# Head of a fused attention and mixture-of-experts kernel: unread products on TensorE, x in two transfers, a copy moved to VectorE

**Profile.** The page is one execution under the profiler, slowest core; times in us unless marked ns, Lnnn a source line. Parts: engine busy times, 40 slices in busy tenths (PEclk is TensorE's granted clock), DMA queues, the critical chain, the costliest instruction groups (busy, mean ns, idle before and its releaser), DMA issues. The chain is left out here.

```text
span 702.0 us, 28294 instructions
## 1 busy us (share of the span) xinstructions
PE 662.5 (94%) x12054; PEld 465.5 (66%) x12054; DVE 412.1 (59%) x1139; ACT 373.6 (53%) x674; POOL 114.8 (16%) x160
## 2 busy tenths in 40 slices
PE   2999999999999999999999999999999999999995
PEld 2656656687566666876676768766766767767764
DVE  4186844765768457657783666578736646632244
ACT  4456565544465755445757554367565348345431
POOL 7400010140000102300001032000100230405460
PEclk9999999999999999999999999999999999999998
DMA  9485352522043525211525342223443602223217
GB/s 254 78 265 114 93 150 50 169 52 54 14 112 93 152 55 172 57 41 25 150 60 136 85 149 61 59 46 80 122 122 65 192 23 95 78 97 125 96 53 246
DMA packets 88100, 72.69 MB, mean 104 GB/s; under 512 B 9222, under 2 KB 81708, under 8 KB 87852
## 3 DMA queue, kind: packets, MB, share of 16 engines
q1 hardware_dynamic: 85676, 66.10, 36.1%
q0 software_dynamic: 2304, 4.81, 2.1%
HBM read 27.88 MB, written 25.31 MB: 76 GB/s over the span
## 5 line engine op out<-in xcount | busy, mean ns | idle before, releaser
L729 ACT COPY hidden<-work 128x512 f32<-128x512 f32 x120 | 69.7, 584 | 66.6 <-PE work L1251 44.0
L1251 PE MATMUL work<-w_qkv,xn_turned 128*128 128x512 f32 x192 | 94.9, 612 | 0.9 <-DVE x_sb L1042 0.9
L1258 PE MATMUL work<-xn_cur,w_qkv 128*128 128x512 f32 x160 | 82.7, 625 | 4.3 <-ACT xn_turned L756 3.7
L729 ACT COPY keys<-work 128x512 f32<-128x512 f32 x96 | 51.5, 588 | 38.0 <-PE work L1291 38.0
L921 DVE TENSOR_TENSOR s_masked<-ps_so,mask_quad 128x512 f32<-128x512 f32 x48 | 33.0, 688 | 59.5 <-PE ps_so L1125 59.2
L1302 PE MATMUL work<-w_out,att_t 128*128 128x128 f32 x512 | 64.8, 281 | 1.2 <-issue 1.2
L1499 ACT ACTIVATE hidden<-ps_h,cols 128x512 f32<-128x512 f32 x56 | 37.9, 688 | 49.4 <-PE ps_h L1696 47.9
L1171 PEld LDWEIGHTS ps_so<-p_t,vals 64*64 64x64 f32 x3072 | 49.7, 135 | 20.1 <-issue 19.1
L1302 PEld LDWEIGHTS work<-w_out,att_t 128*128 128x128 f32 x512 | 59.3, 192 | 5.6 <-issue 4.5
L1125 PEld LDWEIGHTS ps_so<-keys,q_cols 64*32 64x32 f32 x3072 | 45.7, 108 | 23.5 <-issue 23.0
L1291 PE MATMUL work<-r_t,hidden 64*64 64x128 f32 x1536 | 54.2, 276 | 2.3 <-ACT known_cols L729 1.2
(11 more groups left out here) (265 smaller groups left out, 1086.2 us busy)
## 6 DMA issues: line engine op xcount, KB each, us to landing
vals<-hidden SPq DMA_DIRECT2D x192, 64.0 KB
sorted_values<-known_cols SPq DMA_DIRECT2D x48, 256.0 KB, 4.2
vals<-sorted_values SPq DMA_DIRECT2D x24, 512.0 KB, 5.0
vals<-hidden SPq DMA_DIRECT2D x48, 80.0 KB
disp<-keys SPq DMA_DIRECT2D x1, 2112.0 KB, 8.8
xe_all<-disp SPq DMA_DIRECT2D x8, 264.0 KB, 4.4
x_sb<-in_x_dram SPq DMA_DIRECT2D x4, 512.0 KB, 6.5
moe<-keys SPq DMA_DIRECT2D x1, 2048.0 KB, 15.3
```

The costliest lines, as they stand in the source:

```text
L729: nc.scalar.copy(dst, src).then_inc(work_act, 1)
L1251: nc.tensor.matmul(free_bank(step).rearrange("p (a e) -> p a e", a=2), xn_turned[:, t * P:t * P + P], view(w_qkv, 0, P, 1024 + c * 256, [[ ...
L1258: nc.tensor.matmul(free_bank(step, *xt(c, n)), w_qkv[:, o:o + P], xn_cur[:, part * 512:part * 512 + 512], start=True, stop=True).then_inc( ...
```

**Timings so far.**

- median of 3 runs: 702.85 us
- profiled execution, its own time: 703.98 us
- its span: 702.0 us
- TensorE matmul busy: 662.5 us (94%)
- VectorE busy: 412.1 us (59%)
- ScalarE busy: 373.6 us (53%)
- mean granted TensorE clock: 0.993
- first of the sixteen transfers `vals<-hidden` issued: 21.83 us
- `x_sb<-in_x_dram`, 512 KB, shortest time to landing: 4.3 us

**Computes.**

```python
def _layernorm(x, axis=-1, eps=1e-05):
    m = jnp.mean(x, axis=axis, keepdims=True)
    v = jnp.var(x, axis=axis, keepdims=True)
    return (x - m) / jnp.sqrt(v + eps)

q = _merge_heads(x @ w_q, h)
k, v = jnp.split(x @ w_kv, 2, axis=-1)
...
feats = jnp.concatenate([bq.sum(2), bk.sum(2)], axis=-1)      # bucket sums of q and k, 12 heads
R = jax.nn.relu(jnp.einsum('bud,bdv->buv', feats, W))
R = jax.nn.softmax(R, axis=-1)
bk_r = jnp.einsum('buv,bvtd->butd', R, bk)
bv_r = jnp.einsum('buv,bvtd->butd', R, bv)
...
x = x + _L0_attn_ref(_layernorm(x, axis=-1), ...)
x = x + _L0_ffn_ref(_layernorm(x, axis=-1), ...)
```

**Modification.** Three edits in the head. x of the first turn comes in two transfers of four tiles with a semaphore each, and the statistics wait for each half. ScalarE makes the turned columns alone; VectorE copies the plain ones out of the turned ones in SBUF, and then makes the bucket sums. TensorE runs 26 products of the identity with itself before the transposes, and 3 behind them, into a PSUM region that nothing reads before it is written again.

```diff
+    x_half_loaded = [sem(f"x_half_loaded{i}") for i in range(2)]
...
+    xn_copied = sem("xn_copied")
...
-        load_x(0)
+        for half in range(2):
+            rows = slice(half * PART // 2, (half + 1) * PART // 2)
+            sp.dma_start(xg[:, rows, :], xd[:, rows, :]).then_inc(x_half_loaded[half], 16)
...
             src = work[:, n * 512:n * 512 + 512]
-            nc.scalar.copy(xn_cur[:, n * 512:n * 512 + 512], src)
             nc.scalar.copy(view(xn_turned, 0, P, 64 * n, [[P, W], [1, 64]]), src.rearrange("p (u t) -> p t u", t=W)).then_inc(xt_done, 1)
...
-            dve.wait_ge(x_loaded[0], 16)
-            layer_norm_stats(nc, link, lambda t: xg[:, t, :], bn, ln_small, PART, 1e-5, var_ready, WIDE_LN)
+            def arrived(t):
+                if t % (PART // 2) == 0:
+                    dve.wait_ge(x_half_loaded[t // (PART // 2)], 16)
+                return xg[:, t, :]
+
+            layer_norm_stats(nc, link, arrived, bn, ln_small, PART, 1e-5, var_ready, WIDE_LN)
...
         normalise_first()
-        dve.wait_ge(xt_done, 2)
+        for n in range(2):
+            dve.wait_ge(xt_done, n + 1)
+            nc.vector.tensor_copy(xn_cur[:, n * 512:n * 512 + 512].rearrange("p (u t) -> p t u", t=W),
+                                  view(xn_turned, 0, P, 64 * n, [[P, W], [1, 64]])).then_inc(xn_copied, 1)
+        dve.wait_ge(xn_copied, 2)
         bucket_sums()
...
+        def keep_awake(n):
+
+            for _ in range(n):
+                nc.tensor.matmul(ps_so[:, 0:P], ident[:, :], ident[:, :], start=True, stop=True)
...
         pe.wait_ge(ident_ready, 1)
+        keep_awake(26)
         for n in range(2):
             transposed(n)
+        keep_awake(3)
         pe.wait_ge(w_qkv_loaded, 32)
         pe.wait_ge(xt_done, 2)
```

**Estimate beforehand.** TensorE, 94% busy, was taken to bound the kernel; 3.0 us (clock), 1.0 (copies) and 0.2 (split x) gave 4.2 at feats, less 0.2 for transfers: 4.0 us saved, 698.9 us, range 696.8 to 701.6.

**Effect.** The edit cost 4.4% of the run time.

The changed kernel takes 732.35 us (median of 6 runs, 729.48 to 737.8) where the kernel before takes 702.22 us in the same comparison (6 runs, 700.58 to 704.55): a ratio of 1.0444, 95% interval 1.0407 to 1.0482. It is 30 us slower.

A forecast was written before the change was run, and what follows sets the result against it.

The forecast's parts named there:

- Taking the head for all that the change touches: Whole span: TensorE bounds it and engine orders are fixed, so head time carries through unless transfers take it back; 4.0 us.
- The strongest adverse case: Head: clock stays low in the 26 unread products, which end near 12.7 us, delaying transposes 1.5 us; 703.5 us, no separate chance.
- The clock's rise in the head: Head, TensorE: 26 unread products raise the clock from 1.2 to 2.4 GHz before the transposes; v takes about 3.5 us, 3.0 saved.
- ScalarE's two copies fewer: Head, ScalarE: two copies instead of four and faster transposes make the turned columns ready near 13.5 us; 1.0 us saved.
- x in halves: Head, statistics: the second half of x lands hardly earlier than all of x did; 0.2 us saved.
- the forecast for feats: Head, at feats: clock, copies and split x together bring 4.2 us.
- What the transfers give back: Values' sixteen transfers: start only some 1.5 us earlier, the waiting ScalarE copy moves from 38.40 to about 37; 0.2 us lost.

The follow-up runs named there:

- the shifted kernel: The kernel before plus 29 narrow unread products (32 by 8 elements) ahead of the transposes: 734.14 us beside 704.31, ratio 1.0404.

**Why the prediction was wrong: where TensorE's instruction blocks end.**

**The forecast was 698.9 us, 4 us faster; the kernel took 732.35 us, 30 us slower.** The main cause is not what the three edits do in the head. It is that the change puts 115 instruction records more ahead of TensorE's loop. TensorE's instructions are brought in blocks of 256 records, and the shift put block ends inside its densest stretches of small products, where it then waited 2 to 3 us for the next block, once or more in each turn, and its clock fell near most of these waits. With 29 unread products of 32 by 8 elements added to the kernel before, in idle time, and nothing else changed, it took 734.14 us beside 704.31: the whole loss. With the changed kernel's shift filled up to 255 records, almost a whole block, the loss was gone: 702.02 us beside the same 704.31.

**Taking the head for all that the change touches: this is the step that failed.** The argument was that each engine's order is fixed, so time won in the head carries through the loop. The order did carry through; the time did not. The waits of TensorE for its own instructions stood in no term of the forecast, and instructions added in the head change where they fall: 21.7 us of such waits in the scores and values, against 4.0 before. The strongest adverse case that was named, a clock that does not rise and 703.5 us, was another mechanism and 29 us short.

**How the 30 us are made up.** In the two profiled executions (spans 734.0 and 702.0 us) take the way from the first exponential, an activation of ScalarE in the first turn, to the end. TensorE stood idle 19.0 us longer on it (43.0 against 24.0 us); in the scores and values 17.7 us more than before were waits for issue (21.7 against 4.0). The same 11,806 matmul records kept it busy 16.0 us longer (652.1 against 636.1); half of the busy time at the lower clock, (33.3 - 3.4) / 2 = 14.9 us, accounts for most of that, as an estimate. Together 35.0 us; the head's lead of 2.95 us at the first exponential comes off, and the spans differ by 32.0. The second part goes with the first. In the changed kernel TensorE stood idle for 2.33 us until 135.0 us and for 1.24 us from 136.1 us, and from 136.3 to 146.5 us the granted clock was 0.50, the level of 1.2 GHz. Before, the same stretch had only the 1.24 us, and the clock stayed at 1.00. The Trainium skill, "TensorE: Matmul & The Clock Gate", Part 1, says that idleness of the array halves its clock and activity restores it; the trace agrees at this place. A wait of 2.91 us that ended at 584.88 us had no lower clock near it, and why some have and some have not stays open.

**Why a block end costs there and not elsewhere.** In the changed kernel one block holds the end of a turn's values and scores and was gone through in 3.07 us (129.61 to 132.68 us); the next one started to come only at 132.5 us. In the kernel before, the ends of the blocks cut that same dense stretch in two, and a block there lasted over 5 us. Where it too had a block of 3.09 us (100.17 to 103.26 us), the next one started to come 1.7 us after it was begun, and TensorE waited 0.92 us. With the two transfers of mixed values that SyncE issues around this place in each turn cut to an eighth, the kernel with the 29 narrow products took 722.08 us instead of 734.14, and the waits at this place fell from 2.3, 2.4 and 2.7 us to 0.9, 1.2 and 1.3 us: transfers of data under way delay the blocks, but that is some 10 us of the 30, going by the ratios to the kernel before (1.0404 and 1.0262). What makes the fetch of a block start soon in one place (0.8 us after the block before was begun, at 118.62 us) and late in another (2.9 us) is open; it was not tried.

**The clock's rise in the head: right.** The forecast read the values' products, 408 ns a record for half the columns of k's, as TensorE at 1.2 GHz. With the unread products started at 1.62 us the values' products took 3.69 us, not 6.53, and 3.5 had been forecast. The 26 unread products ended at 10.03 us, forecast near 10. The granted clock of 1.00 that the forecast met in the slow stretch was no measurement: the trace's first record of the clock, at the full level, begins at 20.36 us before and at 6.55 us after the change, and ahead of it the views print 1.00.

**ScalarE's two copies fewer, and x in halves: right in kind, x undersized.** The turned columns were to be ready near 13.5 us; the second copy ended at 12.53. The statistics began at 4.03 instead of 5.10 us, so splitting x brought 1.1 us and not the 0.2 counted. The values' products started 1.9 us earlier (12.67 against 14.59), which leaves 0.85 us for the copies, near the 1.0 counted. k began 4.8 us earlier; the forecast for feats was 4.2, measured 4.77 (16.29 against 21.06).

**What the transfers give back: mis-sized.** SyncE's other issues were to let the values' transfers start 1.5 us earlier. One transfer more in its queue and longer issues behind it pushed them: its last issue ahead of them went from 19.55 to 20.87 us, the first of the sixteen from 21.83 to 21.42, 0.4 us earlier, and the copy that waits for them stood at 38.43 instead of 38.40 us, where about 37 had been forecast. Of the 4.77 us of lead at feats 2.95 were left at the first exponential: 1.8 us went there, where 0.2 had been forecast.

**What the change is worth with the blocks in place.** The changed kernel with 255 records ahead of the loop more than the kernel before, and not 115, has a ratio of 0.9972 (0.9941 to 1.0004); without any unread product, and so with the blocks where they were, 0.9967 (0.9941 to 0.9993). Beside 704.31 us these are gains of some 2 us of the 4 forecast, the first of them not clear of zero. The unread products, for which the shift was paid, add none that can be measured: the values' products ran in 3.69 instead of 5.84 us, and ScalarE then waited for the same transfers until 38 to 39 us.

**What to carry to other kernels.**

Adding instructions to a TensorE stream moves every block end behind them, so when a loop nobody touched gets slower, look for "issue" waits that cut a run of equal records and count whether they stand at one place modulo 256; then try the same edit with narrow padding that makes the shift a whole block, before judging the idea itself. Dense stretches of small products are where a block end hurts, the more so beside large transfers, and the lower clock near the waits can double the damage (19.0 us of idle time and 16.0 us of slower products here). Before warming TensorE for an early stage, ask what the stages behind wait for: here it was worth 2.3 us at the feats, and 0.4 us behind sixteen transfers whose issues take over 13 us.

**What the runs showed of the hardware that was not expected.**

- 256 instruction records of small products pass in 3.07 us, and the next block can start to come as late as 2.9 us after they began; TensorE then waits 0.9 to 3.2 us in the middle of a run of equal products.
- Of the seven waits of the changed kernel five had the granted clock at 0.50 near them, for 3.4 to 13.6 us, from 1.5 us before the end of the wait to 2.4 us behind it; those of 1.57 and 2.91 us had not. Where the first of two waits in the scores was cut to 0.94 to 1.29 us and the second stayed at 1.24 us, it did not fall. The kernel before has one fall, at 115.9 us, with no wait over 0.92 us near it, which stays unexplained.
- With an eighth of the bytes in two transfers a turn the shifted kernel went from 4.0% to 2.6% above the kernel before, and the one with its blocks in place only to 0.2% below it (701.11 beside 702.26): these transfers cost time mainly where they delay instructions.
